# Graph attention on one core: the load plan of the edge loop changed (ScalarE without DMAs, a deeper SyncE lead, all gathers on GpSimd, 112-row loads)

## The chip, the cores and the metric

One core of one Trainium2 chip runs the whole kernel. The metric is device time in microseconds of one execution, median of several. Besides the engines that compute (PE or TensorE, DVE or VectorE, ACT or ScalarE, POOL or GpSimd) there is SP (SyncE), which only issues DMAs here.

## What is computed

A graph attention layer on 12,500 nodes and 412,500 edges, sorted by destination; width 96, 8 heads of 12; then a residual and a layer norm.

```python
Q_h = (x @ Wq + bq).reshape(N, H, D)      # K_h, V_h likewise
E = (edge_attr @ We + be).reshape(-1, H, D)
score = K_h[src_idx] * Q_h[dst_idx] / sqrt(D) * E
score = exp(clip(score.sum(-1, keepdims=True), -5.0, 5.0))
wV = segment_sum(V_h[src_idx] * score, dst_idx)
Z  = segment_sum(score, dst_idx)
x  = layernorm(x + (wV / (Z + 1e-6)).reshape(N, 96))
```

## The kernel before

Three stages. First, keys, values and queries of all nodes are computed and stored in DRAM tables (`kv_table`: 192 floats a node; `q_table`: three bf16 parts a node, whose sum is the float). Then the edge loop: 806 chunks of 512 edges, each as 4 groups of 128. Last, sums are divided, the residual added, rows normalised and stored.

In the edge loop every engine has its own instruction stream and they meet at semaphores. For chunk s:

- **POOL** (`step`, L594 to L612) fetches the key and value rows of the sources: one indirect DMA (a gather) for each group of 128 edges, 4 a chunk, into a ring of 16 chunks (`kv`). Before chunk s it waits until `msg_ready` reaches s - 7, so in the steady loop it is at most 8 chunks ahead of DVE (16 at the start, narrowing until chunk 64), and every fourth chunk until ACT has copied the sources' numbers (`src_copied`).
- **One exception**: in the last chunk of each 32 (`ROW_CHUNK`) POOL leaves out the fourth group. ACT fetches its 128 rows with 128 plain DMAs of one row (`load_rows`, L847 to L863; 5 a step, in steps 1 to 26 of the 32) into `row_mem`, and DVE computes that group with two small instructions of its own (L1092, L1111).
- **SP** (`half_round`, L452) waits until PE is done with chunk s - 4, then loads the query rows of chunks s to s + 3 (106 rows each, ring of 8) and the edge attributes of chunks s + 8 to s + 11 (3 DMAs, ring of 16).
- **ACT** makes the one-hot matrix of destinations (`away`, `ohT`) for chunk s + 4, the exponentials of chunk s - 1 (L872, L874), and issues the load of offsets for four chunks at a time (L885, 102 rows).
- **PE** projects edge attributes (L721), selects query rows (L725) and sums messages (L731).
- **DVE** multiplies and reduces scores (L1093 to L1100), forms messages (L1114), transposes attributes (L1122), adds the sums to the accumulator (L1081).

The order is written by hand; `run_steps` (L58) unrolls 32 chunks into a loop body on POOL, ACT and DVE, and 8 on PE.

Of the kernel before, what the change touches and what calls it, by code (L numbers as in the profile page):

```python
# [14 lines left out]
P = 128  # L15
HEADS = 8
# [13 lines left out]
SEL_READ = 106  # L30
SEL_LOAD = 102
RING = 8
KV_RING = 16
HALF = RING // 2
EA_RING = 16
EA_GROUP = 4
EA_AHEAD = EA_RING - RING
# [3 lines left out]
ROW_BLOCK = 32  # L41
ROW_CHUNK = ROW_BLOCK - 1
ROW_START = 1
ROW_STEP = 5
# [38 lines left out]
def gnn_kernel(nc, x, src, dst, edge_attr, Wq, bq, Wk, bk, We, be, Wv, bv, out):  # L83
# [14 lines left out]
    assert EA_GROUP == HALF and EA_AHEAD % EA_GROUP == 0  # L98
# [14 lines left out]
    with ExitStack() as ctx:  # L113
# [7 lines left out]
        iota_i = sb("iota_i", [P, P], I32)  # L121
# [29 lines left out]
        pad_rows = sb("pad_rows", [N_PAD - N, PARTS * D], BF16)  # L151
# [19 lines left out]
        row_idx = sb("row_idx", [1, P], I32)  # L171
        row_mem = sb("row_mem", [P, 2 * D])
# [17 lines left out]
        x_res = sb("x_res", [P, 4 * BATCH * D])[:, :].rearrange("p (u j d) -> p u j d", j=BATCH, d=D)  # L190
# [77 lines left out]
        off_b_in = [sem(f"off_b_in{i}") for i in range(2)]  # L268
        q_win_in = [sem(f"q_win_in{i}") for i in range(RING)]
# [4 lines left out]
        row_idx_in = sem("row_idx_in")  # L274
        rows_allowed = sem("rows_allowed")
        rows_in = [sem(f"rows_in{i}") for i in range(2)]
        kv_in_block = {u: sem(f"kv_in_block{u}") for u in (ROW_CHUNK - KV_RING, ROW_CHUNK)}
# [64 lines left out]

        def landed(engine, sems, c, u, per_load, place=None):
# [10 lines left out]
        def load_bases(engine, first):  # L354

            return nc.values_load_multi_w_load_instructions(  # L356
                base_tab[0:1, bass.ds(first, RING)], engines=(engine.engine,), min_val=0, max_val=N - 1,
                skip_runtime_bounds_check_because=IN_TAB)[1]
# [70 lines left out]
        def _(sp):  # L429
# [16 lines left out]
            sp.dma_start(q_dram[N * PARTS:N_PAD * PARTS, :].rearrange("(n k) d -> n (k d)", k=PARTS), pad_rows[:, :]).then_inc(pad_stored, 16)  # L446

            def load_queries(u, base):

                sp.dma_start(q_win[:, u, :], q_dram[bass.ds(base * PARTS, SEL_READ), :]).then_inc(q_win_in[u], 16)  # L450

            def half_round(s, h, bases, group):  # L452

                sp.wait_ge(pe_step, s - HALF)
                sp.sem_inc(loads_allowed, 1)
                for k in range(min(HALF, C - s) if isinstance(s, int) else HALF):
                    base = sp.value_load(base_tab[0:1, bass.ds(s + k, 1)], min_val=0, max_val=N - 1) if bases is None else bases[k]
# [6 lines left out]
            for h in range(2):  # L464
                load_offsets(sp, h * HALF, h)
# [8 lines left out]
            first_bases = load_bases(sp, 0)  # L474
            for u in range(RING):
                load_queries(u, first_bases[u])
            for g in range(2, EA_RING // EA_GROUP):
                load_edges(sp, g * EA_GROUP, g)

            groups = EA_RING // EA_GROUP  # L480
            rounds = (C - EA_AHEAD) // EA_RING
            for s in range(RING, EA_RING, HALF):
                half_round(s, s // HALF % 2, None, (s + EA_AHEAD) // EA_GROUP % groups)
            with sp.Fori(1, rounds) as i:
                for g in range(groups):
                    if g % 2 == 0:
                        bases = load_bases(sp, i * EA_RING + g * EA_GROUP)
                    half_round(i * EA_RING + g * EA_GROUP, g % 2, bases[g % 2 * HALF:g % 2 * HALF + HALF], (g + EA_AHEAD // EA_GROUP) % groups)
            for s in range(rounds * EA_RING, C, HALF):
                half_round(s, s // HALF % 2, None, (s + EA_AHEAD) // EA_GROUP % groups)  # L490
# [47 lines left out]
        def _(pool):  # L538
            nc.gpsimd.iota(iota_i[:, :], pattern=[[1, P]], base=0, channel_multiplier=0).then_inc(iota_made, 1)
# [17 lines left out]
            nc.gpsimd.memset(pad_rows[:, :], 0.0).then_inc(pad_zeroed, 1)  # L557
# [36 lines left out]
            def step(s, u, _):  # L594
# [10 lines left out]
                for g in range(G):  # L605

                    if u != ROW_CHUNK or g < G - 1:
                        pool.indirect_dma_start(kv[:, slot, g, :], None, kv_dram[:, :],  # L608
                                                bass.IndirectOffsetOnAxis(ap=src_idx[:, u % IDX_RING, g:g + 1], axis=0)
                                                ).then_inc(kv_in_block[u] if u in kv_in_block else kv_in[slot], 16)  # L610

            run_steps(pool, step, C, 0, unroll=ROW_BLOCK, first=2)  # L612
# [30 lines left out]
        def _(pe):  # L643
# [65 lines left out]
            def step(s, u, _):  # L709
# [5 lines left out]
                if projecting:  # L715
# [68 lines left out]
        def _(act):  # L784
# [57 lines left out]
            def load_row_sources(first):  # L842
                edge = (first + ROW_CHUNK) * CHUNK + (G - 1) * P
                for h in range(2):
                    act.dma_start(row_idx[:, h * 64:h * 64 + 64].bitcast(I32), src[bass.ds(edge + h * 64, 64)].rearrange("(a r) -> a r", a=1)).then_inc(row_idx_in, 16)

            def load_rows(k, first):  # L847

                if k == ROW_START:

                    act.wait_ge(row_idx_in, first + 2 * 16)
                    if not isinstance(first, int) or first > 0:
                        act.wait_ge(msg_ready, first)
                    act.sem_inc(rows_allowed, 1)
                p0 = (k - ROW_START) * ROW_STEP
                count = min(ROW_STEP, P - p0)
                if count > 0:
                    nodes = nc.values_load_multi_w_load_instructions(  # L858
                        row_idx[0:1, p0:p0 + count], engines=(act.engine,), min_val=0, max_val=N - 1,
                        skip_runtime_bounds_check_because="sources are numbers of nodes")[1]  # L860
                    for p, node in zip(range(p0, p0 + count), nodes):
                        act.dma_start(row_mem[p:p + 1, :].rearrange("a (r d) -> a r d", r=4),  # L862
                                      kv_dram[bass.ds(node, 1), :].rearrange("a (r d) -> a r d", r=4)).then_inc(rows_in[p % 2], 16)  # L863

            wait_all(act, kv_stored)

            def step(s, u, _):
# [7 lines left out]
                if not isinstance(s, int) or t < C:  # L875
# [5 lines left out]
                    nc.scalar.activation(ohT[:, w, :], away[:, u % 2, :], ACT.Relu, bias=1.0, scale=-1.0).then_inc(ohT_built, 1)  # L881
# [7 lines left out]
                if not isinstance(s, int) or 0 <= s < C // ROW_BLOCK * ROW_BLOCK:  # L889
# [41 lines left out]
        def _(dve):  # L931
# [10 lines left out]
            nc.vector.tensor_copy(iota[:, :], iota_i[:, :]).then_inc(ident_step, 1)  # L942
# [116 lines left out]
            def step(s, u, base):  # L1059
# [22 lines left out]
                if scores:  # L1082
                    here = G - 1 if u == ROW_CHUNK else G
                    if u in kv_in_block:

                        dve.wait_ge(kv_in_block[u], ((a // ROW_BLOCK if isinstance(a, int) else block_now[0]) * (16 * here)) + 16 * here)
                    else:
                        landed(dve, kv_in, a, ua, 16 * G, u)
                    if here < G:
                        for r in range(2):  # L1090
                            dve.wait_ge(rows_in[r], (a - u) * (8 * P // ROW_BLOCK) + 8 * P)
                        nc.vector.tensor_tensor(kqe[:, here, :], row_mem[:, 0:D], q_ps[v][:, here * D:G * D], ALU.mult)  # L1092
                    nc.vector.tensor_tensor(kqe[:, 0:here, :], kv[:, ua, 0:here, 0:D],  # L1093
                                            q_ps[v][:, 0:here * D].rearrange("p (g d) -> p g d", g=here), ALU.mult).then_inc(kq_done, 1)
# [164 lines left out]
```

## Time and profile before

| what | value |
|---|---|
| time, median of 3 runs | 4152.97 us (4152.01 to 4153.87) |
| span of the profiled execution | 5434.3 us, 71738 instructions |
| POOL | busy 3113.2 us (57%); 3199 gathers of 947 ns |
| PE, DVE, ACT busy | 3138.6, 2705.1, 1404.8 us |
| TensorE clock granted | 0.507 of full |
| DMA | busy share 0.57 in the edge loop, 105 GB/s mean |

The profiled execution took far longer than the timed ones: its span alone is 1281 us above the median. No other time of it was recorded. So a row's duration is one thing and the distance between rows another, and a reader has to find the stretches in which engines ran freely.

### The profile page before, as it was taken

What the parts mean: (1) busy time and instruction counts of PE and PEld (TensorE: products, weight loads), DVE (VectorE), ACT (ScalarE), POOL (GpSimd) and SP (SyncE); (2) the same over time, 40 slices, a digit from 0 to 9 for tenths busy, and PEclk for the clock granted to TensorE, in tenths of its full rate; (3) what the DMA queues carried; (4) which work ended last, traced back from release to release, by engine and by line L of the source; (5) the groups of instructions that cost most, each with busy time, mean ns of one, the idle gap of its engine ahead of it and who ended that gap; (6) DMA issues with size and microseconds to landing.
All of it is one profiled execution on the core that took longest, in us unless ns stands there. A gap on an engine that the chain in (4) does not pass through costs nothing.

```text
span 5434.3 us, 71738 instructions
## 1 busy us (share of the span) xinstructions
PE 3138.6 (58%) x16776; PEld 3022.7 (56%) x16777; DVE 2705.1 (50%) x6916; ACT 1404.8 (26%) x3656; POOL 3113.2 (57%) x3336
## 2 busy tenths in 40 slices
PE   5456555565555555555555555555555555555555
PEld 5455555555555555555555555555555555555555
DVE  3545554454544445454444445445554554454546
ACT  2322222222222222222222222222222222222224
POOL 7355555555555555555555555555655555555554
PEclk7555555555555555555555555555555555555555
DMA  7556565655655555555555655555556555655553
GB/s 220 101 98 106 99 106 100 105 103 100 109 101 102 103 107 100 103 104 102 102 101 102 108 103 100 102 102 106 103 104 105 101 104 99 108 101 104 104 100 94
DMA packets 1538978, 573.17 MB, mean 105 GB/s; under 512 B 1395583, under 2 KB 1459488, under 8 KB 1538665
## 3 DMA queue, kind: packets, MB, share of 16 engines
q1 hardware_dynamic: 1347507, 195.79, 26.5%
q0 software_dynamic: 155632, 319.23, 26.3%
q10 hardware_dynamic: 35526, 55.51, 3.7%
q14 instruction: 304, 2.49, 0.2%
q8 instruction: 9, 0.15, 0.0%
HBM read 547.38 MB, written 22.87 MB: 105 GB/s over the span
## 4 chain that ended last, share of the span: by engine, by line
ACTq 35%; issue 29%; ACT 13%; DVE 10%; another core or an unknown queue 5%; PE 3%; DVEq 1%; POOL 0%; POOLq 0%
ACTq L862 26%; ACTq L858 7%; ACT away L878 6%; ACT ohT L881 4%; DVE eaT L1122 2%; DVE kqe L1096 2%; ACT msg_mem L872 2%; PE bank L721 2%; DVE kqe L1093 1%; DVE msg_mem L1114 1%; ACT bank L874 1%; PE bank L731 1%; ACTq L419 1%; DVEq L356 1%
## 5 line engine op out<-in xcount | busy, mean ns | idle before, releaser
L608 POOL DMA_INDIRECT kv_mem<-kv_table,src_idx x3199 | 3028.8, 947 | 2253.2 <-DVE msg_mem L1114 1161.4
L721 PE MATMUL bank<-w_e,eaT 97*128 97x96 f32 x6448 | 1637.1, 433 | 1227.5 <-DVE eaT L1122 857.4
L721 PEld LDWEIGHTS bank<-w_e,eaT 97*128 97x128 f32 x6448 | 1450.0, 328 | 1364.0 <-DVE eaT L1122 931.4
L731 PE MATMUL bank<-oh,msg_mem 128*104 128x32 f32 x6448 | 1298.3, 346 | 915.6 <-issue 912.3
L731 PEld LDWEIGHTS bank<-oh,msg_mem 128*104 128x104 f32 x6448 | 1256.8, 288 | 876.1 <-issue 872.6
L872 ACT ACTIVATE msg_mem<-score 128x32 f32<-128x32 f32 x806 | 184.7, 229 | 3835.8 <-issue 3260.0
L1105 DVE TENSOR_TENSOR oh<-bank,rel 128x128 f32<-128x128 f32 x806 | 232.0, 288 | 1623.7 <-ACT bank L874 1166.5
L1081 DVE TENSOR_TENSOR accT<-bank,accT 104x32 f32 x806 | 154.7, 192 | 912.5 <-remote 455.9
L878 ACT ACTIVATE away<-off_mem,minus_row 96x512 bf16<-96x512 uint8 x806 | 568.8, 706 | 7.1 <-issue 6.8
L1122 DVE STREAM_TRANSPOSE eaT<-ea_mem 96x512 f32<-96x512 f32 x806 | 564.6, 701 | 0.0
L881 ACT ACTIVATE ohT<-away 96x512 bf16<-96x512 bf16 x806 | 507.5, 630 | 34.0 <-issue 8.0
L1096 DVE TENSOR_TENSOR kqe<-kqe,bank 128x384 f32<-128x384 f32 x806 | 446.0, 553 | 27.5
L1100 DVE TENSOR_REDUCE raw_score<-kqe 128x32 f32<-128x384 f32 x806 | 445.4, 553 | 27.8
L725 PE MATMUL bank<-q_win,ohT 96*128 96x96 bf16 x3224 | 431.7, 282 | 39.2 <-issue 37.3
L1093 DVE TENSOR_TENSOR kqe<-kv_mem,bank 128x384 f32<-128x384 f32 (+1 forms) x806 | 436.7, 542 | 5.5 <-issue 5.1
L725 PEld LDWEIGHTS bank<-q_win,ohT 96*128 96x128 bf16 x3224 | 413.3, 160 | 46.5 <-issue 37.0
L1114 DVE TENSOR_TENSOR msg_mem<-kv_mem,bank 128x384 f32<-128x384 f32 (+1 forms) x806 | 435.6, 540 | 0.0
L874 ACT ACTIVATE bank<-score 128x32 f32<-128x32 f32 x806 | 147.3, 183 | 0.1
L1129 DVE TENSOR_SCALAR score<-raw_score 128x32 f32<-128x32 f32 x806 | 134.2, 166 | 0.0
L692 PE MATMUL bank<-w_kvq,accT 97*125 97x96 f32 x200 | 39.2, 376 | 69.0 <-issue 57.4
L692 PEld LDWEIGHTS bank<-w_kvq,accT 97*125 97x125 f32 x200 | 36.4, 283 | 71.8 <-issue 60.6
L1041 DVE TENSOR_TENSOR msg_mem<-bank,msg_mem 125x384 f32<-125x384 f32 x25 | 13.9, 555 | 80.9 <-issue 41.5
(98 smaller groups left out, 533.0 us busy)
## 6 DMA issues: line engine op xcount, KB each, us to landing
ea_mem<-in_edge_attr_dram SPq DMA_DIRECT2D x603, 256.0 KB
row_mem<-kv_table ACTq DMA_DIRECT2D x3200, 0.8 KB
kv_mem<-kv_table,src_idx POOLq DMA_INDIRECT x3199
off_mem<-offset_by_chunk ACTq DMA_DIRECT2D x199, 204.0 KB
q_win<-q_table SPq DMA_DIRECT2D x806, 19.9 KB
kv_table<-kv_mem SPq DMA_DIRECT2D x25, 336.0 KB
q_table<-msg_mem ACTq DMA_DIRECT2D x25, 252.0 KB
x_res<-in_x_dram SPq DMA_DIRECT2D x25, 168.0 KB
```

Of the source, the lines that this page charges most:

```text
L608: pool.indirect_dma_start(kv[:, slot, g, :], None, kv_dram[:, :], bass.IndirectOffsetOnAxis(ap=src_idx[:, u % IDX_RING, g:g + 1], axis=0)) ...
L721: nc.tensor.matmul(e_ps[v][:, g * D:(g + 1) * D], eaT[:, v, g * P:(g + 1) * P], w_e[:, :], start=True, stop=True)
L725: last = nc.tensor.matmul(q_ps[v][:, g * D:(g + 1) * D], ohT[:, u, g * P:(g + 1) * P], q_win[0:SEL, u, :], start=(g == 0), stop=(g == G - ...
L731: last = nc.tensor.matmul(sums_of(s, v), msg[:, w, g, :], oh[:, w % DEPTH, g, :], start=(g == 0), stop=(g == G - 1), skip_group_check=True)
L862: act.dma_start(row_mem[p:p + 1, :].rearrange("a (r d) -> a r d", r=4), kv_dram[bass.ds(node, 1), :].rearrange("a (r d) -> a r d", r=4)).t ...
L878: nc.scalar.activation(away[:, u % 2, :], off_b[0:SEL, w, :], ACT.Abs, bias=minus_row[0:SEL, 0:1]).then_inc(away_done, 1)
L881: nc.scalar.activation(ohT[:, w, :], away[:, u % 2, :], ACT.Relu, bias=1.0, scale=-1.0).then_inc(ohT_built, 1)
L1093: nc.vector.tensor_tensor(kqe[:, 0:here, :], kv[:, ua, 0:here, 0:D], q_ps[v][:, 0:here * D].rearrange("p (g d) -> p g d", g=here), ALU.mul ...
L1096: nc.vector.tensor_tensor(kqe[:, :, :], kqe[:, :, :], e_ps[v].rearrange("p (g d) -> p g d", g=G), ALU.mult).then_inc(kqe_done, 1)
L1100: nc.vector.tensor_reduce(raw_score[:, :], kqe[:, :, :].rearrange("p g (h d) -> p (g h) d", d=HD), AX_X, ALU.add).then_inc(heads_summed, 1)
L1114: nc.vector.tensor_tensor(msg[:, um % MSG_RING, 0:here, 0:D].rearrange("p g (h d) -> p g h d", d=HD), kv[:, um, 0:here, D:2 * D].rearrange ...
L1122: nc.vector.transpose(eaT[0:D, w % DEPTH, :], ea[:, w, :]).then_inc(ea_turned, 1)
```

## The change

POOL fetches all four groups of every chunk again. ACT issues no DMA in the edge loop: neither rows of sources nor offsets. SP loads offsets, query rows and edge attributes together, for chunks s + 8 to s + 11, when PE is done with chunk s - 4; the rings of queries and offsets hold 16 chunks, and the residual's buffer also serves as two small constants' memory to make room. Query loads have 112 rows instead of 106, offset loads 112 instead of 102 (96 are used in each). Loop bodies of POOL, ACT, DVE and PE are 16 chunks.

```diff
-SEL_READ = 106
-SEL_LOAD = 102
-RING = 8
+SEL_READ = 112
+SEL_LOAD = 112
+RING = 16
...
             def half_round(s, h, bases):
                 sp.wait_ge(pe_step, s - HALF)
                 sp.sem_inc(loads_allowed, 1)
-                for k in range(min(HALF, C - s) if isinstance(s, int) else HALF):
-                    ...
-                    load_queries(h * HALF + k, base)
-                if not isinstance(s, int) or s + EA_AHEAD < C:
-                    load_edges(sp, s + EA_AHEAD, group)
+                t = s + AHEAD
+                if not isinstance(s, int) or t < C:
+                    load_offsets(sp, t, h)
+                    for k in range(min(HALF, C - t) if isinstance(s, int) else HALF):
+                        ...
+                        load_queries(h * HALF + k, base)
+                    load_edges(sp, t, h)
...
-                    if u != ROW_CHUNK or g < G - 1:
-                        pool.indirect_dma_start(...)
+                    pool.indirect_dma_start(...)
-            run_steps(pool, step, C, 0, unroll=ROW_BLOCK, first=2)
+            run_steps(pool, step, C, 0, first=4)
...
-                    if w % HALF == HALF - 1 and (not isinstance(t, int) or t + HALF + 1 < C):
-                        load_offsets(act, t + HALF + 1, w // HALF)
-                    if u == 0:
-                        load_row_sources(s)
-                    if u >= ROW_START:
-                        load_rows(u, s - u)
-            run_steps(act, step, C, 1, lead=DEPTH, unroll=ROW_BLOCK, ahead=IDX_RING + EA_GROUP)
+            run_steps(act, step, C, 1, lead=DEPTH, ahead=IDX_RING + EA_GROUP)
```

How the streams move. POOL, the end of the loop body (`kv_mem<-kv_table,src_idx` is a gather; the branch closes the loop), before:

```order
L608 DMA kv_mem<-kv_table,src_idx 128x192 x8
L55 REGISTER_ALU
L603 REGISTER_ALU
L608 DMA kv_mem<-kv_table,src_idx 128x192 x4
L55 REGISTER_ALU
L608 DMA kv_mem<-kv_table,src_idx 128x192 x4
L55 REGISTER_ALU
L608 DMA kv_mem<-kv_table,src_idx 128x192 x7
L63 REGISTER_ALU
L63 COMPARE_AND_BRANCH
L608 DMA kv_mem<-kv_table,src_idx 128x192 x24
```

and now:

```order
L608 DMA kv_mem<-kv_table,src_idx 128x192 x8
L52 REGISTER_ALU
L604 REGISTER_ALU
L608 DMA kv_mem<-kv_table,src_idx 128x192 x4
L52 REGISTER_ALU
L608 DMA kv_mem<-kv_table,src_idx 128x192 x4
L52 REGISTER_ALU
L608 DMA kv_mem<-kv_table,src_idx 128x192 x8
L60 REGISTER_ALU
L60 COMPARE_AND_BRANCH
L608 DMA kv_mem<-kv_table,src_idx 128x192 x24
```

The body ends with 8 gathers for two chunks where there were 7, and holds 64 for 16 chunks instead of 127 for 32. It is run 46 times instead of 23. In all there are 256 + 46 x 64 + 24 = 3224 gathers; before, 254 + 23 x 127 + 24 = 3199.

ACT, one step of the edge loop, before:

```order
L872 ACTIVATE msg_mem<-score 128x4x8
L874 ACTIVATE bank2<-score 128x32
L878 ACTIVATE away<-off_mem,minus_row 96x512
L881 ACTIVATE ohT<-away 96x512
L419 DMA off_mem<-offset_by_chunk 102x2048
L858 TENSOR_LOAD row_idx
L862 ISA
L862 DMA row_mem<-kv_table 1x192
L862 ISA
L862 DMA row_mem<-kv_table 1x192
L862 ISA
```

and now, two steps:

```order
L848 ACTIVATE msg_mem<-score 128x4x8
L850 ACTIVATE bank2<-score 128x32
L854 ACTIVATE away<-off_mem,minus_row 96x512
L857 ACTIVATE ohT<-away 96x512
L848 ACTIVATE msg_mem<-score 128x4x8
L850 ACTIVATE bank3<-score 128x32
L854 ACTIVATE away<-off_mem,minus_row 96x512
L857 ACTIVATE ohT<-away 96x512
L814 CAST src_idx<-src_tab 128x16
```

The load of numbers into registers, the row DMAs and the offset load are gone from between the activations.

SP, the head of its loop body, before (one `half_round` is 4 query and 3 edge loads):

```order
L356 TENSOR_LOAD base_tab
L454 REGISTER_ALU
L450 ISA
L450 DMA q_win<-q_table 106x96
L450 ISA
L450 DMA q_win<-q_table 106x96
L450 ISA
L450 DMA q_win<-q_table 106x96
L450 ISA
L450 DMA q_win<-q_table 106x96
L401 ISA
```

and now:

```order
L355 TENSOR_LOAD base_tab
L453 REGISTER_ALU
L418 REGISTER_ALU
L418 DMA off_mem<-offset_by_chunk 112x2048
L449 ISA
L449 DMA q_win<-q_table 112x96
L449 ISA
L449 DMA q_win<-q_table 112x96
L449 ISA
L449 DMA q_win<-q_table 112x96
L449 ISA
L449 DMA q_win<-q_table 112x96
```

The offset load stands ahead of the four query loads, and these are now for the chunks whose edges follow them.

## Rows read from the trace of the kernel before

**Rows 1.** The page's head: span, then busy us (share) xinstructions of each engine.
```profile
span 5434.3 us, 71738 instructions
PE 3138.6 (58%) x16776; PEld 3022.7 (56%) x16777; DVE 2705.1 (50%) x6916; ACT 1404.8 (26%) x3656; POOL 3113.2 (57%) x3336
```

**Rows 2.** The chain that ended last, share of the span by line.
```profile
ACTq L862 26%; ACTq L858 7%; ACT away L878 6%; ACT ohT L881 4%; DVE eaT L1122 2%; DVE kqe L1096 2%; ACT msg_mem L872 2%; PE bank L721 2%; DVE kqe L1093 1%; DVE msg_mem L1114 1%; ACT bank L874 1%; PE bank L731 1%; ACTq L419 1%; DVEq L356 1%
```

**Rows 3.** Groups by line: out<-in xcount | busy, mean ns | idle before, releasers.
```profile
L608 POOL DMA_INDIRECT kv_mem<-kv_table,src_idx x3199 | 3028.8, 947 | 2253.2 <-DVE msg_mem L1114 1161.4 <-issue 1015.5 <-ACT src_idx L813 70.2
L872 ACT ACTIVATE msg_mem<-score 128x32 f32<-128x32 f32 x806 | 184.7, 229 | 3835.8 <-issue 3260.0 <-DVE score L1129 575.8
```

**Rows 4.** Timeline of ACT, 197 to 233 us: start, duration, line, [idle before].
```profile
197.70 0.23 ACT L872 ACTIVATE msg_mem<-score 128x32 f32<-128x32 f32 x1 [2.46 <-DVE score L1129]
...
211.87 0.23 ACT L872 ACTIVATE msg_mem<-score 128x32 f32<-128x32 f32 x1 [2.81 <-issue]
...
216.11 0.23 ACT L872 ACTIVATE msg_mem<-score 128x32 f32<-128x32 f32 x1 [2.62 <-issue]
...
220.54 12.16 ACTq L862 DMA_DIRECT2D row_mem<-kv_table  x5
232.75 0.23 ACT L872 ACTIVATE msg_mem<-score 128x32 f32<-128x32 f32 x1 [15.02 <-issue]
```

**Rows 5.** Timeline of PE, two chunks one after the other.
```profile
2014.89 2.00 PE L721 MATMUL bank<-w_e,eaT 97*128 97x96 f32 x8
...
2018.38 2.00 PE L721 MATMUL bank<-w_e,eaT 97*128 97x96 f32 x8
```

**Rows 6.** Timeline of POOL while it fills the ring at the start.
```profile
69.72 1.06 POOL L608 DMA_INDIRECT kv_mem<-kv_table,src_idx  x1 [6.04 <-DMA kv_table<-kv_mem]
...
90.28 0.95 POOL L608 DMA_INDIRECT kv_mem<-kv_table,src_idx  x1 [0.31 <-issue]
...
149.12 1.14 POOL L608 DMA_INDIRECT kv_mem<-kv_table,src_idx  x1 [0.31 <-issue]
209.85 0.95 POOL L608 DMA_INDIRECT kv_mem<-kv_table,src_idx  x1 [59.59 <-ACT src_idx L813]
```

**Rows 7.** Timeline: POOL's last gather, ACT's last exponential of the loop.
```profile
5344.73 0.95 POOL L608 DMA_INDIRECT kv_mem<-kv_table,src_idx  x1 [0.30 <-issue]
...
5366.12 0.23 ACT L872 ACTIVATE msg_mem<-score 128x32 f32<-128x32 f32 x1 [3.09 <-DVE score L1129]
```

**Rows 8.** Timeline of ACT: batches of the query stage, and the copy POOL waits for.
```profile
66.09 0.48 ACT L825 CAST msg_mem<-bank 125x384 bf16<-125x384 f32 x1 [1.65 <-PE bank L692]
...
104.47 4.90 ACTq L834 DMA_DIRECT2D q_table<-msg_mem  x2
...
159.14 0.48 ACT L825 CAST msg_mem<-bank 125x384 bf16<-125x384 f32 x1 [10.94 <-remote]
...
172.08 0.48 ACT L825 CAST msg_mem<-bank 125x384 bf16<-125x384 f32 x1 [0.47 <-DMA q_table<-msg_mem]
...
208.86 0.19 ACT L813 CAST src_idx<-src_tab 128x16 int32<-128x16 int16 x1
```

**Rows 9.** Timelines at two loop heads of POOL; L608's count in 0:3654 us.
```profile
1786.44 0.54 DVE L1114 TENSOR_TENSOR msg_mem<-kv_mem,bank 128x384 f32<-128x384 f32 x1
1787.87 0.95 POOL L608 DMA_INDIRECT kv_mem<-kv_table,src_idx  x1 [1.33 <-issue]
...
3654.59 0.95 POOL L608 DMA_INDIRECT kv_mem<-kv_table,src_idx  x1 [0.30 <-issue]
...
0.00:3654.00 3654.00, 2044.05 (x2159) 0.51 0.57 107
```

**Rows 10.** Timeline of the DMA queues: one `half_round` of SP, one offset load.
```profile
203.23 0.28 ACTq L419 DMA_DIRECT2D off_mem<-offset_by_chunk  x1
...
1742.77 1.64 SPq L450 DMA_DIRECT2D q_win<-q_table  x4
1744.61 4.60 SPq L401 DMA_DIRECT2D ea_mem<-in_edge_attr_dram  x3
```

More of the change, by code:

```diff
@@ L29 @@
 SEL = WIN * PARTS
-SEL_READ = 106
-SEL_LOAD = 102
-RING = 8
+SEL_READ = 112
+SEL_LOAD = 112
+RING = 16
 KV_RING = 16
-HALF = RING // 2
+HALF = 4
 EA_RING = 16
 EA_GROUP = 4
-EA_AHEAD = EA_RING - RING
+AHEAD = 8
+BASES = 8
 IDX_RING = 16
@@ L40 @@
 IDX_AHEAD = 12
[L41 to L44, printed above, removed]
 NP = 125
@@ L97, in gnn_kernel @@
     EPS_LN = 1e-5
-    assert EA_GROUP == HALF and EA_AHEAD % EA_GROUP == 0
+    assert EA_GROUP == HALF and EA_RING == RING == KV_RING == IDX_RING and AHEAD % HALF == 0 and AHEAD + HALF < RING
     assert NQ * NJ == FULL and FULL == C - 1 and NP * TILES == N
@@ L267, in gnn_kernel @@
         ea_in = [sem(f"ea_in{i}") for i in range(EA_RING // EA_GROUP)]
-        off_b_in = [sem(f"off_b_in{i}") for i in range(2)]
-        q_win_in = [sem(f"q_win_in{i}") for i in range(RING)]
+        off_b_in = [sem(f"off_b_in{i}") for i in range(RING // HALF)]
+        q_win_in = [sem(f"q_win_in{i}") for i in range(RING // HALF)]
         src_copied = sem("src_copied")
@@ L273, in gnn_kernel @@
         kv_in = [sem(f"kv_in{i}") for i in range(KV_RING)]
[L274 to L277, printed above, removed]
         pe_step = sem("pe_step")
@@ L341, in landed_half, with landed_queries @@
                 engine.wait_ge(off_b_in[u // HALF], (c - u) * (16 // RING) + 16)
+        def landed_queries(engine, c, u):
+            if isinstance(c, int):
+                engine.wait_ge(q_win_in[u // HALF], 16 * (min(HALF, C - c) if c + HALF > C else HALF) + 16 * HALF * (c // RING))
+            else:
+                engine.wait_ge(q_win_in[u // HALF], (c - u) * (16 * HALF // RING) + 16 * HALF)
         def landed(engine, sems, c, u, per_load, place=None):
@@ L356, in load_bases @@
             return nc.values_load_multi_w_load_instructions(
-                base_tab[0:1, bass.ds(first, RING)], engines=(engine.engine,), min_val=0, max_val=N - 1,
+                base_tab[0:1, bass.ds(first, BASES)], engines=(engine.engine,), min_val=0, max_val=N - 1,
                 skip_runtime_bounds_check_because=IN_TAB)[1]
@@ L445, in _, with half_round @@
             sp.wait_ge(pad_zeroed, 1)
-            sp.dma_start(q_dram[N * PARTS:N_PAD * PARTS, :].rearrange("(n k) d -> n (k d)", k=PARTS), pad_rows[:, :]).then_inc(pad_stored, 16)
+            sp.dma_start(q_dram[N * PARTS:N_PAD * PARTS, :].rearrange("(n k) d -> n (k d)", k=PARTS), pad_rows).then_inc(pad_stored, 16)
             def load_queries(u, base):
-                sp.dma_start(q_win[:, u, :], q_dram[bass.ds(base * PARTS, SEL_READ), :]).then_inc(q_win_in[u], 16)
-            def half_round(s, h, bases, group):
+                sp.dma_start(q_win[:, u, :], q_dram[bass.ds(base * PARTS, SEL_READ), :]).then_inc(q_win_in[u // HALF], 16)
+            def half_round(s, h, bases):
                 sp.wait_ge(pe_step, s - HALF)
                 sp.sem_inc(loads_allowed, 1)
-                for k in range(min(HALF, C - s) if isinstance(s, int) else HALF):
-                    base = sp.value_load(base_tab[0:1, bass.ds(s + k, 1)], min_val=0, max_val=N - 1) if bases is None else bases[k]
-                    load_queries(h * HALF + k, base)
-                if not isinstance(s, int) or s + EA_AHEAD < C:
-                    load_edges(sp, s + EA_AHEAD, group)
+                t = s + AHEAD
+                if not isinstance(s, int) or t < C:
+                    load_offsets(sp, t, h)
+                    for k in range(min(HALF, C - t) if isinstance(s, int) else HALF):
+                        base = sp.value_load(base_tab[0:1, bass.ds(t + k, 1)], min_val=0, max_val=N - 1) if bases is None else bases[k]
+                        load_queries(h * HALF + k, base)
+                    load_edges(sp, t, h)
             sp.wait_ge(off8_stored, 32)
-            for h in range(2):
+            for h in range((AHEAD + HALF) // HALF):
                 load_offsets(sp, h * HALF, h)
@@ L473, in _ @@
             wait_all(sp, q_stored)
[L474 to L483, printed above, removed]
+            for first in range(0, AHEAD + HALF, BASES):
+                first_bases = load_bases(sp, first)
+                for k in range(min(BASES, AHEAD + HALF - first)):
+                    load_queries(first + k, first_bases[k])
+            load_edges(sp, 2 * EA_GROUP, 2)
+            groups = RING // HALF
+            rounds = (C - AHEAD) // RING
+            lead = AHEAD // HALF
+            for s in range(HALF, RING, HALF):
+                half_round(s, (s // HALF + lead) % groups, None)
             with sp.Fori(1, rounds) as i:
@@ L486, in _ @@
                     if g % 2 == 0:
[L487 to L490, printed above, removed]
+                        bases = load_bases(sp, i * RING + g * HALF + AHEAD)
+                    half_round(i * RING + g * HALF, (g + lead) % groups, bases[g % 2 * HALF:g % 2 * HALF + HALF])
+            for s in range(rounds * RING, C - AHEAD, HALF):
+                half_round(s, (s // HALF + lead) % groups, None)
             sp.wait_ge(most_ready, 1)
@@ L722, in step @@
                                          w_e[:, :], start=True, stop=True)
-                    landed(pe, q_win_in, s, u, 16)
+                    if u % HALF == 0:
+                        landed_queries(pe, s, u)
                     for g in range(G):
-                        last = nc.tensor.matmul(q_ps[v][:, g * D:(g + 1) * D], ohT[:, u, g * P:(g + 1) * P], q_win[0:SEL, u, :],
+                        last = nc.tensor.matmul(q_ps[v][:, g * D:(g + 1) * D], ohT[:, u % MSG_RING, g * P:(g + 1) * P], q_win[0:SEL, u, :],
                                                 start=(g == 0), stop=(g == G - 1), skip_group_check=True)
@@ L840, in _ @@
             act.wait_ge(minus_row_set, 1)
[L842 to L865, printed above, removed]
             def step(s, u, _):
@@ L880, in step @@
                     act.wait_ge(away_done, t + 1)
[L881 removed]
+                    nc.scalar.activation(ohT[:, w % MSG_RING, :], away[:, u % 2, :], ACT.Relu, bias=1.0, scale=-1.0).then_inc(ohT_built, 1)
                     if isinstance(s, int) and s == -1:
                         nc.scalar.copy(accT[:, N // 2:N], acc_first[:, 0:1].to_broadcast((P, N - N // 2))).then_inc(acc_zeroed, 1)
[L884 to L885 removed]
                 if u % IDX_GROUP == 0 and (not isinstance(s, int) or s > 0):
                     copy_sources(s + IDX_AHEAD, (u + IDX_AHEAD) % IDX_RING)
[L889 to L895 removed]
+            run_steps(act, step, C, 1, lead=DEPTH, ahead=IDX_RING + EA_GROUP)
             def further(c, extra):
@@ L1082, in step @@
                 if scores:
[L1083 to L1094, printed above, removed]
+                    landed(dve, kv_in, a, ua, 16 * G, u)
+                    nc.vector.tensor_tensor(kqe[:, :, :], kv[:, ua, :, 0:D],
+                                            q_ps[v][:, 0:G * D].rearrange("p (g d) -> p g d", g=G), ALU.mult).then_inc(kq_done, 1)
                     dve.wait_ge(kq_done, a + 1)
@@ L1129, in step @@
                     nc.vector.tensor_scalar(score[:, ua % 2, :], raw_score[:, :], -5.0, 5.0, ALU.max, ALU.min).then_inc(score_ready, 1)
-            block_now = []
             def bases_of(i):
                 bases = []
-                block_now[:] = [i]
                 def base_of(u):
-                    if u % RING == 0:
-                        bases[:] = load_bases(dve, i * ROW_BLOCK + u - SUM_LAG)
-                    return bases[u % RING]
+                    if u % BASES == 0:
+                        bases[:] = load_bases(dve, i * RING + u - SUM_LAG)
+                    return bases[u % BASES]
                 return base_of
-            run_steps(dve, step, C, SUM_LAG, bases_of, lead=TURN_LEAD, unroll=ROW_BLOCK, ahead=DEPTH + EA_GROUP)
+            run_steps(dve, step, C, SUM_LAG, bases_of, lead=TURN_LEAD, ahead=DEPTH + EA_GROUP)
             def further(c, extra):
```

33 lines of the change are left out of this document (13 added, 20 removed).

## The prediction

> **What bounds the kernel now.** The page's head comes first, and it shows no bound: in a span of 5434.3 us no engine is busy above 58% [rows 1]. The chain that ended last names ACT: 26% of the span is its line L862, the issuing of row DMAs, 7% is L858, which loads their numbers [rows 2]. A reader who stops here expects a large gain from taking them away. But the span is 1281 us above the median of the runs timed (4152.97 us), so first it must be asked which of the two the chain explains. The timeline of ACT answers it. From the exponential at 197.70 us to that at 211.87 there are three steps, each with 5 row DMAs: 14.17 us, 4.72 a step. The step from 216.11 to 232.75, of the same instructions, took 16.64, and its five DMA issues 12.16 [rows 4]. The kernel waits for nothing there; ACT's instructions pass at an even slow pace. Such stretches fill the row of L872, 3260 us of "issue" before it [rows 3], and I read them as belonging to the recording, since the timed runs have no room for them.
>
> So I look for an engine whose work alone, at its free pace, fills the timed run. PE in a free stretch needs 3.49 us a chunk [rows 5], times 806: 2813 us. ACT needs 4.72 in a step with row DMAs; at about 3.5 in the 6 others of 32 (they wait for PE's pace), a mean of (26 x 4.72 + 6 x 3.5)/32 = 4.49 a chunk, 3620 us. POOL: between the gathers at 90.28 and 149.12 lie 47 periods, 1.252 us each [rows 6], that is 0.947 of work and 0.30 between. Four of them are 5.01 us a chunk, the longest of the three. All 3199: first gather at 69.72 us [rows 6]; 3198 periods, 4003.9; from the start of the last gather to the end 5434.3 - 5344.7 = 89.6 [rows 1, 7]. Sum 4163.2. The last term is too long for a timed run: DVE was chunks behind the gathers, and the last exponential came 21.4 us after the last gather [rows 7]. If nothing of that were left, the sum would be 4141.8. The median, 4153.0, lies in the middle of these bounds, with no room left for a POOL that stands still. I conclude that in the timed runs POOL issues gathers without a pause from 70 us to the end, and that it sets the time.
>
> One wait must vanish for that: POOL stood 59.59 us before the gather at 209.85, for ACT's copy of source numbers [rows 6]. It vanishes in a free run. The query stage ran at 1.44 us a batch when free (9 batches from 159.14 to 172.08), while its DMA issues took 4.90 for two at 104.47 [rows 8]. 25 batches from 66.09 at 1.44 end at 102; the copy comes 208.86 - 172.08 = 36.8 later, at 139, and POOL asks for it at 150.4. 11 us to spare.
>
> **The change part by part, and its sum.**
>
> *POOL, 25 gathers more.* 3224 instead of 3199, each 1.252 us on the engine that never pauses: 25 x 1.252 = **+31.3 us**. Nothing hides it.
>
> *POOL, the loop closes 46 times instead of 23.* The gather behind the loop's branch at 1787.87 us starts 1.33 after its predecessor's end, where 0.30 is usual [rows 9]. Charged to the branch that is 1.03 x 23 = +23.7 us. But DVE's message at 1786.44 ended at 1786.98, 0.9 us before [rows 9], and that is what POOL's first instruction of the body waits for. At the loop head where that wait was over early (2159 = 17 x 127 gathers lie before it, those of the first 254 included), the gap at 3654.59 is 0.30, no more than anywhere else [rows 9]. The bounds are 0 and +23.7; I take 0, as from the head without a wait.
>
> *ACT, 3200 row DMAs, their number loads and the offset loads go.* In 650 steps this is 4.72 against 3.5 us, some 790 us of ACT's time in all. All lies under POOL's 5.01 a chunk and gives 0 in the timed run. In a profiled one it will show as hundreds of us. At the start it moves the source copy earlier, where there are 11 us to spare already: 0. Were ACT the bound after all, the gain is the rival below.
>
> *DVE, two small instructions in each 32 chunks go.* DVE is busy 2705.1 us of the span [rows 1]: hidden, 0.
>
> *SP takes the offset load and leads by 8 to 12 chunks.* Its half round is 1.64 for four queries and 4.60 for three edge loads, and gains 0.28 for the offsets [rows 10]: 6.5 us in each 20.0 that POOL needs for four chunks. Behind the offset load in SP's queue stand the four query loads and the edges; all have 12 chunks now, 60 us, to land. The start has one more offset load and four more query loads (0.28 + 1.64) ahead of the third group of edges, which nobody needs for 8 chunks. 0. If this cover failed, PE would be late, DVE's messages too, and only past 8 chunks, 40 us, POOL.
>
> *112 rows instead of 106 and 102.* A few more bytes in loads that POOL never waits for, unless they are 40 us late: 0, both ways.
>
> *The end.* DVE follows the last gather as before: 0, between -3 and +3 for what differs in how far it is behind.
>
> Sum on the profile's terms: 4163.2 + 31.3 = 4194.5 with the whole tail, 4173.1 with the shortest. On the median, to which both bounds are equally near: 4153.0 + 31.3 = **4184.3 us**, 0.75% slower.
>
> **The rivals.**
>
> *A, not slower: ACT sets the timed run, not POOL.* The place is ACT's step with five row DMAs. If some of the slow pace is there without recording too, ACT at 5 us a chunk gives 4153 by itself, and POOL has pauses. It decides only if POOL's period is also shorter than the trace says: with 70 us ahead and about 79 behind, 3223 periods stay within 4153 when one is at most (4153 - 149)/3223 = 1.242 us, 10 ns below the 1.252 shown. At 1.235 the time would be 149 + 3980 = 4129 us. For it: the recording slowed ACT's issues from 4.72 to 16.64 in a step, so it may cost POOL a few ns in every period. Against it: two engines would have to agree within 0.3% by chance, and 47 POOL periods in a row were even while the others crawled. 8%.
>
> *B, slower by twice as much: the loop head costs.* 23 more at 1.03: 4184.3 + 23.7 = 4208 us. For it: the many heads with a gap near 1.3. Against it: the head with 0.30, and that the gaps are ended by DVE. The Trainium skill, "Runtime: NRT & Kernel Launch", section Instruction fetch mechanics, says a taken branch whose target is not in the current window stalls until the page is fetched. By that rule this change would pay twice as often, or, as the body is half as long and likelier to stay in the window, less often; the head at 3654.59 speaks against it. 6%.
>
> *C, no change: the 25 gathers are hidden.* If POOL still paused at the start, say 30 us for the source copy, an earlier ACT would give these back: 4153 + 31 - 30 = 4154 us. For it: 11 us of margin is worked out from a disturbed stretch. Against it: then the sum above would have to lose 30 us elsewhere, and the copy waits on the query stage, which the change doesn't touch. 5%.
>
> **How the numbers follow.** Forecast 81%, A 8%, B 6%, C 5%. The forecast's own range is 4178 to 4190. For 8 in 10 with something of B and C, and the bounds of the tail around 31.3, I take 4172 to 4196. What a measurement of this kernel can tell from no change is 0.2%, 8.3 us. Slower by more: the forecast and B, less a little, 86%. Within: C and the border of A, 5%. Faster: A and a bit, 9%.
>
> **What the profile after would show.** POOL L608 x3224, still 947 ns and 0.30 between; its idle time before L608, 2253 us now, mostly gone, the waits on DVE's message first. ACT's lines L862 and L858 gone from the chain, POOL's L608 in it. If the recording still slows engines, the span stays above the timed median, but far below 5434: 4190 to 4700. Loop heads with 0.30 where DVE's message is early. A count of 3224 with a median under 4161 makes the prediction wrong, and then POOL's period in free stretches decides between A and C; one above 4200 with gaps near 1.3 at each head makes B right.

## The result, and the profile after

| what | before | after |
|---|---|---|
| time, median, run side by side | 4153.42 us (4152.01 to 4153.88, 4 runs) | 4177.01 us (4176.37 to 4182.14, 4 runs) |
| ratio | | 1.0061, interval 1.0049 to 1.0073 |
| span of the profiled execution | 5434.3 us, recorded again 4151.5 | 4180.3 us |
| gathers | 3199 | 3224 |

The change made the kernel 23.6 us slower; by the interval, 20.4 to 30.3. The forecast was 31.3 slower, 4184.3.

The page of the changed kernel, its head, its chain by line and the groups that answer to [rows 1 to 3]:

```profile
span 4180.3 us, 61383 instructions
PE 3066.0 (73%) x16776; PEld 2966.9 (71%) x16777; DVE 2728.0 (65%) x6866; ACT 1402.6 (34%) x3656; POOL 3135.4 (75%) x3361
...
POOL kv_mem L608 61%; DMA kv_mem<-kv_table,src_idx 5%; DVE kqe L1056 1%; DVE kqe L1053 1%; DVE msg_mem L1069 1%; DVE eaT L1076 1%; PE bank L721 0%; DVE y_stats L1169 0%; DVE oh L1065 0%; PE bank L732 0%; POOLq L52 0%; DVE raw_score L1060 0%
...
L608 POOL DMA_INDIRECT kv_mem<-kv_table,src_idx x3224 | 3051.1, 946 | 991.1 <-issue 970.1
...
L1053 DVE TENSOR_TENSOR kqe<-kv_mem,bank 128x384 f32<-128x384 f32 x806 | 444.8, 552 | 1044.6 <-DMA kv_mem<-kv_table,src_idx 1041.8
...
L848 ACT ACTIVATE msg_mem<-score 128x32 f32<-128x32 f32 x806 | 184.7, 229 | 2652.3 <-DVE score L1083 2652.3
```

ACT's DMA lines are gone from the chain, and the gathers head it. DVE's idle time ends with a gather that lands, ACT's with DVE: everybody waits for POOL. POOL is "busy" 75%, and yet it is the bound: 3224 gathers of 946 ns, and 0.30 us before each. A summary of waits (engine, line, releaser: us, times, longest) shows how even that is:

```profile
ACT msg_mem L848 <- DVE score L1083: 2652.3, 806, 6.8
...
DVE kqe L1053 <- DMA kv_mem<-kv_table,src_idx: 1041.8, 521, 5.0
POOL kv_mem L608 <- issue: 970.1, 3176, 2.9
```

970.1 / 3176 is 0.305 us, with one of 2.9 among them. A head of the loop with 1.3, as in [rows 9], occurs at none of the 46.

The start and the end, POOL's timeline (start, duration, [idle before <-releaser]), answering to [rows 6, 7]:

```profile
72.98 1.38 POOL L608 DMA_INDIRECT kv_mem<-kv_table,src_idx  x1 [6.71 <-DMA kv_table<-kv_mem]
...
154.80 0.95 POOL L608 DMA_INDIRECT kv_mem<-kv_table,src_idx  x1 [0.30 <-issue]
158.60 0.94 POOL L608 DMA_INDIRECT kv_mem<-kv_table,src_idx  x1 [2.85 <-issue]
159.85 0.95 POOL L608 DMA_INDIRECT kv_mem<-kv_table,src_idx  x1 [0.30 <-issue]
...
4107.52 0.94 POOL L608 DMA_INDIRECT kv_mem<-kv_table,src_idx  x1 [0.30 <-issue]
```

The gather at 158.60 is the 65th, the first of chunk 16, the one that stood 59.59 us in [rows 6]. One pause is left, 2.85 - 0.30 = 2.55 us. From the 65th gather on all distances are 1.250 us (1.24 to 1.27); the 63 before, while the query stage runs, are 1.299 on average and up to 1.70. The mean of them all is 1.2510, and with it the span is a sum: 72.98 + 3223 x 1.2510 + 2.55 + 72.8 from the start of the last gather to the end = 4180.3.

This profile is of the slowest of the four timed runs, 4182.1 us, 5.1 above their median; a difference between it and a profile of the kernel before is not the difference of the medians.

### The profile page after: what moved, and what is told of

Its sections match the earlier page's. It is cut to its first block, busy times and chain, and to the rows that moved or that the text cites. A ratio compares the mean times of both kernels' runs of the same rounds, so it can differ in the third digit from the quotient of the medians.

```text
span 4180.3 us, 61383 instructions
## 1 busy us (share of the span) xinstructions
PE 3066.0 (73%) x16776; PEld 2966.9 (71%) x16777; DVE 2728.0 (65%) x6866; ACT 1402.6 (34%) x3656; POOL 3135.4 (75%) x3361
## 4 chain that ended last, share of the span: by engine, by line
POOL 61%; issue 22%; DVE 6%; DMA 5%; PE 1%; POOLq 1%; DVEq 0%; ACT 0%; ACTq 0%
POOL kv_mem L608 61%; DMA kv_mem<-kv_table,src_idx 5%; DVE kqe L1056 1%; DVE kqe L1053 1%; DVE msg_mem L1069 1%; DVE eaT L1076 1%; PE bank L721 0%; DVE y_stats L1169 0%; DVE oh L1065 0%; PE bank L732 0%; POOLq L52 0%; DVE raw_score L1060 0%; POOLq L605 0%; DVE accT L1050 0%; DVEq L355 0%
## 5 line engine op out<-in xcount | busy, mean ns | idle before, releaser
L608 POOL DMA_INDIRECT kv_mem<-kv_table,src_idx x3224 | 3051.1, 946 | 991.1 <-issue 970.1
L732 PE MATMUL bank<-oh,msg_mem 128*104 128x32 f32 x6448 | 1258.1, 359 | 6.2 <-DVE msg_mem L1069 6.2
L732 PEld LDWEIGHTS bank<-oh,msg_mem 128*104 128x104 f32 x6448 | 1211.1, 293 | 6.8 <-DVE msg_mem L1069 6.8
L1053 DVE TENSOR_TENSOR kqe<-kv_mem,bank 128x384 f32<-128x384 f32 x806 | 444.8, 552 | 1044.6 <-DMA kv_mem<-kv_table,src_idx 1041.8
L1069 DVE TENSOR_TENSOR msg_mem<-kv_mem,bank 128x384 f32<-128x384 f32 x806 | 438.6, 544 | 0.0
L1083 DVE TENSOR_SCALAR score<-raw_score 128x32 f32<-128x32 f32 x806 | 163.5, 203 | 0.0
L631 POOL TENSOR_TENSOR kv_mem<-kv_mem,x_res 125x384 f32<-125x384 f32 x25 | 24.9, 1000 | 26.9 <-DVE kv_mem L1163 26.9
```

Of the source, the lines that this page charges most:

```text
L732: last = nc.tensor.matmul(sums_of(s, v), msg[:, w, g, :], oh[:, w % DEPTH, g, :], start=(g == 0), stop=(g == G - 1), skip_group_check=True)
L1053: nc.vector.tensor_tensor(kqe[:, :, :], kv[:, ua, :, 0:D], q_ps[v][:, 0:G * D].rearrange("p (g d) -> p g d", g=G), ALU.mult).then_inc(kq_d ...
L1069: nc.vector.tensor_tensor(msg[:, um % MSG_RING, :, 0:D].rearrange("p g (h d) -> p g h d", d=HD), kv[:, um, :, D:2 * D].rearrange("p g (h d ...
```

## The experiments

The kernel before was run beside each set: medians 4153.4, 4152.9 and 4153.1 us. Times below are medians, the ratios are to those runs. POOL's "period" is the mean distance of two gathers with pauses taken out; a "pause" is an idle time less the usual 0.30.

**e5, the kernel before, recorded once more.** No edit.

> The kernel before, unchanged, recorded once more. If the slow stretches of its first record belong to recording and not to the kernel, the span is 4145 to 4156 now, as the same kernel with 112-row loads was recorded in 4146.8. Theory W: 3199 gathers at 1.2506 us without a pause but the one at the start. If 7 us of the timed run are pauses that ScalarE's row DMAs cause, they stand as gaps over 0.30 before gathers.

Measured 4153.3 us (one run), span 4151.5. The page's head, the line for ACT's exponential in its waits, and POOL's timeline:

```profile
span 4151.5 us, 71738 instructions
PE 3049.2 (73%) x16776; PEld 2959.8 (71%) x16777; DVE 2702.1 (65%) x6916; ACT 1402.7 (34%) x3656; POOL 3110.4 (75%) x3336
...
ACT msg_mem L872 <- issue: 1438.0, 438, 8.2
```

```profile
69.34 1.06 POOL L608 DMA_INDIRECT kv_mem<-kv_table,src_idx  x1 [5.98 <-DMA kv_table<-kv_mem]
...
149.85 0.95 POOL L608 DMA_INDIRECT kv_mem<-kv_table,src_idx  x1 [0.30 <-issue]
158.64 0.95 POOL L608 DMA_INDIRECT kv_mem<-kv_table,src_idx  x1 [7.84 <-issue]
...
397.72 0.94 POOL L608 DMA_INDIRECT kv_mem<-kv_table,src_idx  x1 [1.86 <-DVE msg_mem L1114]
398.97 0.94 POOL L608 DMA_INDIRECT kv_mem<-kv_table,src_idx  x1 [0.30 <-issue]
...
4078.19 0.95 POOL L608 DMA_INDIRECT kv_mem<-kv_table,src_idx  x1 [0.31 <-issue]
```

The same program, 1283 us shorter. The slow stretches of [rows 4] belonged to one recorded execution; why it was slow stays open. With them gone the sum can be made for before: 69.34 + 3198 x 1.2507 + 7.54 + 1.56 + 73.3 = 4151.5. It has two pauses, 9.1 us together, where the changed kernel has 2.55.

The difference of 6.5 us is not yet what the change gave back. In both records the 65th gather starts at the same moment, 158.64 and 158.60: the changed kernel's first pause is shorter because POOL itself came later there (first gather 3.6 us later, 64th gather 5.0). What the 65th gather waits for is ACT's copy of source numbers; in each of the nine records after the first that have this pause it starts 0.8 us after the copy's end. In the changed kernel the copy comes at

```profile
146.61 0.23 ACT L848 ACTIVATE msg_mem<-score 128x32 f32<-128x32 f32 x1 [5.01 <-DVE score L1083]
...
157.62 0.19 ACT L814 CAST src_idx<-src_tab 128x16 int32<-128x16 int16 x1
```

11.01 us after the edge loop's first exponential, which started late in this record; in the kernel before it is 15.31 us (timeline under e7, below). This distance can be compared between records, the pause can't: when the first exponential comes depends on the query stage, whose last batch lies 20.2 us before it in all eleven.

**e6, the changed kernel with 49 gathers left out**, one in each 16th chunk.

```diff
-                for g in range(G):
+                for g in range(G - 1 if u % RING == 15 and (not isinstance(s, int) or s > 15) else G):
```

> The changed kernel, but GpSimd leaves out the last gather of every 16th chunk from the 32nd on: 3175 gathers, 49 fewer (DVE computes on the slot's old rows there, so these rows' part of the output is left out). Nothing else moves. Theory W: 49 x 1.2506 = 61.3 us less, 4177.0 - 61.3 = 4115.7, with a slope of exactly one gather's period. If another engine or the DMAs were near being the bound, less than that: 4120 or more.

Measured 4115.8 us (4114.7 to 4119.2, 5 runs), ratio 0.9913 [0.9899, 0.9926]. 61.2 us for 49 gathers, 1.249 each (with the scatter of both medians, some 0.1 either way). The slope of the time in gathers is POOL's period, which is what "the bound" should mean. Its record has no pause at all.

**e1, the kernel before with all four gathers on POOL and no row DMAs.**

```diff
-                    if u != ROW_CHUNK or g < G - 1:
+                    if True:
...
-                    if u == 0:
-                        load_row_sources(s)
-                    if u >= ROW_START:
-                        load_rows(u, s - u)
```

> The kernel before with all four gathers of every chunk on GpSimd and no row DMAs on ScalarE; SyncE's leads, ScalarE's offset loads, 106 and 102 rows and bodies of 32 chunks stay. Theory W (GpSimd's gathers are the wall, the changed kernel moved only their number): 25 more gathers at 1.25 us on 4153.4 are 4184.7; if the 7 us that the change cost less than that (23.6 instead of 31.3) were pauses that row DMAs caused in the kernel before, 4177. Rival L (SyncE's deeper lead or the 112 rows gave 7 us back): 4184 to 4185, clearly above the changed kernel. Its profile should have no slow stretches on ScalarE, and a span near the time.

Measured 4178.8 us (4177.1 to 4180.6), ratio 1.0061 [1.0048, 1.0075], 25.4 us slower: the whole effect of the change, with the old rings, the old lead of SP, 32-chunk loops and offsets loaded by ACT. All the rest of the change is worth nothing that these runs can tell, which is to within some 5 us.

**e2, the kernel before without row DMAs and with 3199 gathers.** The other half of e1. DVE reads a constant in place of the rows and doesn't wait for any.

```diff
-                    if u == 0:
-                        load_row_sources(s)
-                    if u >= ROW_START:
-                        load_rows(u, s - u)
```

> The kernel before, but ScalarE issues none of the 3200 row DMAs and DVE uses a constant tile for that group (those rows' part of the output is left out). GpSimd still has 3199 gathers. Theory W with nothing on ScalarE's side: 4153, the same. If row DMAs cost the kernel before 7 us somewhere (start, or pauses of GpSimd): 4146. Rival A (ScalarE's row steps set the time before): well below 4146 only if a gather takes less than 1.25 us. The profile shows where GpSimd pauses, if it does.

Measured 4146.6 us (4144.6 to 4149.0, 11 runs), ratio 0.9986 [0.9977, 0.9995]: 6.8 us faster, 2.1 to 9.6 by the interval. The row DMAs, taken at 0, cost something.

**e7, all gathers on POOL, and the row DMAs issued and waited for as well.**

```diff
-                    if u != ROW_CHUNK or g < G - 1:
+                    if True:
...
-                    if here < G:
+                    if u == ROW_CHUNK:
```

> The kernel before with all gathers on GpSimd and the 3200 row DMAs still issued by ScalarE, and waited for by DVE, though nothing reads their rows. With the kernel without them at 4178.8: if row DMAs cost 7 us by themselves, 4185.6; if they cost nothing, 4178.8. Rival: they cost only as bytes in the start, then the pause before the 65th gather is longer than 2.6 us.

Measured 4182.4 us (4180.8 to 4184.1), ratio 1.0071 [1.0057, 1.0085]. Beside e1 that is +3.7 for the row DMAs, with 3224 gathers in both. It is less than e2's 6.8, and the records show one reason: the kernel before has the second pause of 1.56, and neither e7, e1 nor e2 has it. In e7 POOL has two gathers more to make before that point, 2.5 us.

Where they are paid is seen in ACT's timeline from the first exponential of the edge loop to the copy of source numbers (L813), that the 65th gather waits for. The kernel before (e5's record):

```profile
142.34 0.23 ACT L872 ACTIVATE msg_mem<-score 128x32 f32<-128x32 f32 x1 [4.83 <-DVE score L1129]
...
144.33 2.05 ACTq L862 DMA_DIRECT2D row_mem<-kv_table  x5
146.43 0.23 ACT L872 ACTIVATE msg_mem<-score 128x32 f32<-128x32 f32 x1 [2.47 <-DVE score L1129]
...
148.90 2.03 ACTq L862 DMA_DIRECT2D row_mem<-kv_table  x5
150.98 0.23 ACT L872 ACTIVATE msg_mem<-score 128x32 f32<-128x32 f32 x1 [2.92 <-issue]
...
154.05 2.03 ACTq L862 DMA_DIRECT2D row_mem<-kv_table  x5
156.12 0.23 ACT L872 ACTIVATE msg_mem<-score 128x32 f32<-128x32 f32 x1 [3.52 <-issue]
...
157.65 0.19 ACT L813 CAST src_idx<-src_tab 128x16 int32<-128x16 int16 x1
```

and without row DMAs (e2):

```profile
142.71 0.23 ACT L872 ACTIVATE msg_mem<-score 128x32 f32<-128x32 f32 x1 [4.70 <-DVE score L1123]
145.86 0.23 ACT L872 ACTIVATE msg_mem<-score 128x32 f32<-128x32 f32 x1 [1.53 <-DVE score L1123]
149.02 0.23 ACT L872 ACTIVATE msg_mem<-score 128x32 f32<-128x32 f32 x1 [1.54 <-DVE score L1123]
...
153.71 0.19 ACT L813 CAST src_idx<-src_tab 128x16 int32<-128x16 int16 x1
```

Steps of 4.09, 4.55 and 5.14 us stand against 3.16. From the exponential to the copy it is 15.31 us with row DMAs and 11.00 without. (The same pair is 15.19 in e7, 11.26 in e1.) Here ACT is not under POOL's 5.01 a chunk: POOL has run ahead, DVE has its chunks. Without row DMAs a step goes at DVE's pace (ACT waits for its score), with them at ACT's own: the exponential starts 0.05 us after the fifth row DMA's issue ends. The second pause, 1.56 at 397.72, ends with DVE's message. DVE's selection (L1105) there waits for the exponential of ACT, still in row steps. It isn't in every such record (e3, with the same row steps and the first exponential 2.9 us earlier, has none):

```profile
394.31 0.55 DVE L1100 TENSOR_REDUCE raw_score<-kqe 128x32 f32<-128x384 f32 x1
396.06 0.29 DVE L1105 TENSOR_TENSOR oh<-bank,rel 128x128 f32<-128x128 f32 x1 [1.19 <-ACT bank L874]
```

**e9, the kernel before with the row DMAs begun in step 4 of each 32**, behind that copy. This makes no DMA less.

```diff
-ROW_START = 1
+ROW_START = 4
```

> The kernel before with one constant changed: ScalarE begins its row DMAs in step 4 of each 32 instead of step 1 (26 steps as before, so they end in step 29). In step 4 the copy of source numbers stands ahead of the row DMAs. Theory: the row DMAs cost time only because, in steps 1 to 3, they hold back the copy that the 65th gather waits for, by 4.2 us (15.2 against 11.0 us from the first exponential to the copy). Then that distance is 11.0 again, the pause before the 65th gather shrinks by 4.2 us, the number of gathers stays 3199, and the time is 4.2 us shorter: 4149. Rival: the pause belongs to the wait for the query stage and the distance plays no part, or what is won is lost at the 255th gather: 4153, no change.

Measured 4147.2 us (4145.6 to 4149.8, 11 runs), ratio 0.9985 [0.9976, 0.9994]: 5.9 faster, a little more than expected, and as much, within the scatter, as leaving the row DMAs out (e2). ACT's timeline, and POOL's before the 65th gather:

```profile
144.73 0.23 ACT L872 ACTIVATE msg_mem<-score 128x32 f32<-128x32 f32 x1 [4.87 <-DVE score L1129]
...
155.74 0.19 ACT L813 CAST src_idx<-src_tab 128x16 int32<-128x16 int16 x1
156.21 2.05 ACTq L862 DMA_DIRECT2D row_mem<-kv_table  x5
```

```profile
151.73 0.94 POOL L608 DMA_INDIRECT kv_mem<-kv_table,src_idx  x1 [0.30 <-issue]
156.72 0.94 POOL L608 DMA_INDIRECT kv_mem<-kv_table,src_idx  x1 [4.05 <-issue]
```

11.01 again, with all row DMAs behind. The pause before the 65th gather is 4.05 - 0.30 = 3.75, with a first exponential 2.4 us later than e5's, and there is no second one. So the cost was not that the row DMAs take ACT's time all along, but that three steps of them stood ahead of one copy at one moment.

**e3, the kernel before with 112 rows, and e4, the changed kernel with 106 and 102.**

```diff
-SEL_READ = 106
-SEL_LOAD = 102
+SEL_READ = 112
+SEL_LOAD = 112
```

> The kernel before with query and offset loads of 112 rows, alone. Theory W: GpSimd never waits for these, 4153 within 2 us. Rival L: the loads' spread costs or gives the missing 7 us, 4146 (or 4160).

> The changed kernel with 106 and 102 rows again, alone. Theory W: 4177 within 2 us. Rival L: 4184, the 7 us come from the spread of these loads over the DMA engines.

Measured: e3 4149.7 us (4147.5 to 4152.4, 11 runs), ratio 0.9991 [0.9982, 1.0]; e4 4178.8 (4174.9 to 4179.5, 5 runs), 1.7 above the changed kernel's median and within its scatter. 112 rows are no worse; whether they win a microsecond or three stays open. In e3's profile the pause before the 65th gather is 4.0 us shorter than in e5's: the copy came 3.0 earlier, since the query stage ended earlier, and the 64th gather 1.0 later. But the first exponential wanders between 139.4 and 146.6 us from profile to profile, with the end of the query stage, and there is one of each kernel.

**e8, the opposite direction: SP fetches a second group of each 32 chunks by row DMAs.** 3175 gathers, 24 fewer than before; 22 rows behind each of six half rounds; 112 rows too.

```diff
+                    for p, node in zip(range(p0, p1), nodes):
+                        sp.dma_start(row_mem2[p:p + 1, :]..., kv_dram[bass.ds(node, 1), :]...).then_inc(rows2_in[p % 2], 16)
...
-                    if u != ROW_CHUNK or g < G - 1:
+                    if g < G - 1 or not (u == ROW_CHUNK or u == 15 and not (isinstance(s, int) and (s == 15 or s > 783))):
```

> The kernel before with 112-row loads, and a second group in each 32 chunks fetched by plain row DMAs, here issued by SyncE (chunk 16 of each 32, from the 48th on, 22 rows behind each of six half rounds). GpSimd has 3175 gathers. Theory W: 24 x 1.2506 = 30.0 us below 4149.7, 4119.7; if each thousand row DMAs costs the 2 us that the kernel before seems to pay, 4126. Rival: SyncE's half rounds with 22 rows take over 20 us, PE comes late and it is slower than 4149.

Measured 4131.2 us (4129.8 to 4132.8, 5 runs), ratio 0.9947 [0.9933, 0.9961]. Right in kind, 11.5 short in size. Besides the pause at the 65th gather (5.2) there are six up to 499 us, 9.5 together, of which this is the largest:

```profile
341.01 0.94 POOL L638 DMA_INDIRECT kv_mem<-kv_table,src_idx  x1 [0.30 <-issue]
346.05 0.94 POOL L638 DMA_INDIRECT kv_mem<-kv_table,src_idx  x1 [4.10 <-DVE msg_mem L1144]
```

A POOL with less to do reaches sooner the limit of 8 chunks ahead of DVE, and DVE has not caught up with its late start by then: it waits for no gather before 800 us here, where in e2 it does before 400. After 499 us there is no pause. In all its record has 14.7 us of pauses and e3's has 3.6, which is nearly the whole 11.5.

**e10, e8 with the row DMAs of ACT from step 4.** The same one-line edit as in e9.

> The kernel whose SyncE fetches a second group of each 32 chunks, with the same constant changed: ScalarE's row DMAs from step 4. 3175 gathers. Theory: the pause before the 65th gather, 5.48 us, shrinks by 4.2, the later pauses (11 us in six places up to 499 us, POOL waiting for VectorE's messages) stay: 4127. Rival: POOL then only reaches VectorE's limit earlier, and the later pauses grow by what the first one shrank: 4131, no change.

Measured 4127.0 us (4124.3 to 4128.3, 5 runs), ratio 0.9936 [0.9922, 0.9949]. Its profile (span 4122.4) has no pause at the 65th gather and five later ones of 8.8 us in all (idle time less 0.30 each, the shortest 0.33). It is the fastest of all, e6 with its missing gathers aside: 26 us below before and 50 below the changed kernel.

## Why the prediction was right, and where its size was off

The forecast, 4184.3, was 7.3 us above the measured 4177.0. This lies inside the stated 4172 to 4196 and 1 us below the forecast's own 4178 to 4190.

*The bound.* Right. The period of POOL was 1.2505 to 1.2512 us in the eleven profiles after the first, against 1.252 read from a stretch of 47 in [rows 6]. e6 shows the time's slope in the changed kernel to be just that, and for the kernel before, 25 gathers lie between e2 and e1, 32.2 us. The page before, with 57% for POOL and ACT's lines on top of the chain [rows 1, 2], was no guide; that its span was not the timed run's was.

*"Issues gathers without a pause", "11 us to spare".* Wrong, and this is the step behind the miss. Its first ground was that the median lay between the bounds 4141.8 and 4163.2, "with no room left". These are 21 us apart, and the pauses were in there: e5 has 4142.4 without them, with a tail of 73.3, and 9.1 of pauses. That the median fell in the middle showed nothing. Its second ground was the query stage, priced at 1.44 us a batch from 9 batches in [rows 8], the first of them after 10.94 us of idling. In e5 a batch takes 2.35 (25 of them from 65.77 to 122.7), and 20 of the 25 wait for the stores of the table:

```profile
ACT msg_mem L825 <- DMA q_table<-msg_mem: 32.2, 20, 4.8
```

(e5's waits.) The stage ends near 122 us, not at 102. The other two terms of the margin came out: the copy follows the last batch by 35.5 us (36.8 in the forecast), and POOL asks for it at 150.8 (150.4). So the copy comes at 157.7, not at 139, and POOL stands 7.54 us in e5.

*ACT's row DMAs, "0".* The mis-sized term of the sum; it was put at 0 on the strength of that margin. In the steady loop it is 0: e5 has no pause after the one at 397.72. At the start, with the margin negative, the earlier copy counts in full: 4.3 us (15.31 to 11.01), and where the second pause stands, 1.56 more, 5.9 in all. In timed runs e2, e7 and e9 put it at 6.8, 3.7 and 5.9 us. +31.3 less 5.9 is +25.4; e1 measured +25.4 and the changed kernel +23.6. The rest of 1.8 is within the scatter of the start (the first gather lies between 68.3 and 73.0 us in the eleven profiles) and of the medians.

*25 gathers, +31.3.* Right by itself: with row DMAs in both and the copy equally late, e7 is 29.5 us above the kernel before run beside it (which has the second pause, e7 has not); with it early in both, e1 is 32.2 above e2.

*The loop heads, 0.* Right: 46 heads, gaps of 0.30, e1 with 23 costs the same. Rival B falls. The Trainium skill, "Runtime: NRT & Kernel Launch", section Instruction fetch mechanics, has a taken branch stall when its target isn't in the current window. On POOL no head shows one, with either length of body: the gather at 397.72 in e5, the first of the loop, does stand 1.86, but for DVE's message, and in e2, e3 and e9, with the same body, it follows after 0.30.

*SP's queue, the deeper lead.* Right. A half round in the changed kernel, the timeline of SP's queue:

```profile
1753.67 0.33 SPq L418 DMA_DIRECT2D off_mem<-offset_by_chunk  x1
1754.20 1.86 SPq L449 DMA_DIRECT2D q_win<-q_table  x4
1756.25 4.91 SPq L400 DMA_DIRECT2D ea_mem<-in_edge_attr_dram  x3
```

7.1 us of each 20.0, for 6.5 forecast. e1, with the old lead, has the same time, within some 5 us.

*Rivals A and C.* A spoke of the kernel before: ACT would set its time. It falls with e2, where all row DMAs go and only 6.8 us with them, and with e5, where POOL pauses 9.1 us in the whole run. C had the right mechanism, an earlier copy that gives something back, but a fifth of the size that it needed: 5.9 us instead of 30.

## What to carry to other kernels

When an engine issues one kind of instruction at an even distance for most of the run, add up start, count times period, and end; what doesn't fit is a pause, and a pause can be looked up. Don't take the end from bounds that are wider than the pauses in question. Work on an engine below the bound is free only where that engine isn't itself being waited for: in the first steps, before the pipeline has settled, the order of two things in its stream can cost more than both are worth later. To move a small chore behind a hand-over (e9, one constant) gave as much as to take it away.

## What the runs showed that was not expected

One record of a kernel can be 31% long (5434.3 us) and the next, of the same program, within 0.1% of its timed runs (4151.5). Compare a profile's span with the timed median first, and if they differ read only durations and even stretches from it. And the gather's period hardly depends on the row DMAs: in the same long stretch, without them on ACT and with them, POOL did the same number, one apart.

```profile
157.00:4000.00 3843.00, 2905.25 (x3073) 0.50 0.78 135
```

```profile
157.00:4000.00 3843.00, 2903.97 (x3072) 0.50 0.79 135
```

(The changed kernel, then e5: stretch, us, POOL's busy time and gathers, granted clock, DMA share, GB/s.) The TensorE clock was granted at 0.50 of full in both, which is its lower level, 1.2 GHz. The DMA load is nearly the same in the two, so this says nothing of the period under another load. The start does: among the first 64 gathers, beside the query stage, the mean distance is 1.27 to 1.31 us in the eleven profiles, with single ones up to 1.70 (the DMA engines busy 0.90, 213 GB/s from 70 to 152 us in the changed kernel), and 1.250 from the 65th on. What in that stage lengthens a gather was not tested.
